# Attention thresholds by DMA and VectorE, squares split over two engines, and the expert scatter moved into the batch loop

## The edit

`taus` is written to memory (`tau_rows`) at the end of `front`, and for each pair of heads read back spread over 104 partitions. VectorE adds it (`shift`). GpSimd does relu and square for the pair's first head, VectorE both in one instruction for the second. Each expert gets a bin of rows in memory; every batch counts its rows (`rank`, `places`) and scatters them with five indirect DMAs. The expert passes lose their loop and the transposes of `up`; ScalarE copies the expert's first weights, the first bias is folded into a max and into the second bias, and the output is stored in pieces. The priorities of the scheduler are other numbers.

```diff
-PRIORITY = {("mid", "pe"): -150, ("mid", "dve"): 225, ("front", "pe"): 100, ...
+PRIORITY = {("front", "act"): 225, ("back", "pe"): 125, "st": 250, "weigh": -275, ...
...
+    def tau_out():
+        wait_read(sp, "taus")
+        for hh in range(2):
+            for c in range(2):
+                r = 32 * (2 * hh + c)
+                sp.dma_start(tau_rows[:, hh, HALF * c:HALF * c + HALF], tauB[r:r + PAIRS, :]).then_inc(tau_written, 16)
+    def tau_in_(p):
+        if p > 1:
+            for hh in range(2):
+                wait_read(sp, ("st", (p - 1) * NT - 1, hh))
+        sp.dma_start(tau_all[:, p % 2]..., tau_rows[p:p + 1]....broadcast_to([TW, 2 * N])).then_inc(tau_in[p % 2], 16)
...
     def square(u, hh):            # GpSimd
         wait_read(pool, ("st", u, hh))
         r = RW[:, (2 * u + hh) % RING_W, :]
+        g.tensor_scalar(r, r, 0.0, None, ALU.max).then_inc(relu_done, 1)
+        pool.wait_ge(relu_done, u + 1)
         g.tensor_tensor(r, r, r, ALU.mult).then_inc(square_done, 1)
+    def scatter():
+        pool.wait_ge(place_ready, 1)
+        pool.wait_ge(xs_ready, 1)
+        for t in range(NT):
+            w = TW if t < NT - 1 else LAST
+            g.indirect_dma_start(out=x_bins, out_offset=bass.IndirectOffsetOnAxis(ap=place_u[0:w, t:t + 1], axis=0),
+                                 in_=xn[0][0:w, t, 0:D], in_offset=None).then_inc(scattered, 16)
...
-                mm(P(keys[hh])[0:TW, c, 0:HALF], kpB[...], qpB[...], start=True, stop=False)
-        for c in range(2):
-            for hh in range(2):
-                r = 32 * (2 * hh + c)
-                last = mm(P(keys[hh])[0:TW, c, 0:HALF], selp[r:r + PAIRS, p, :], tauB[r:r + PAIRS, :], start=False, stop=True)
+                last = mm(P(keys[hh])[0:TW, c, 0:HALF], kpB[...], qpB[...], start=True, stop=True)
...
-    def relu(u, hh):              # VectorE
-        V.tensor_scalar(halves(RW[...]), P(key)[0:TW, :, 0:HALF], 0.0, None, ALU.max).then_inc(READ(key), 1)
+    def shift_(u, hh):
+        dve.wait_ge(tau_in[p % 2], 16 * (p // 2) + 16)
+        V.tensor_tensor(halves(RW[...]), P(key)[0:TW, :, 0:HALF], halves(tau_all[:, p % 2, hh, :]), ALU.add).then_inc(READ(key), 1)
+    def square(u, hh):
+        r = RW[:, (2 * u + hh) % RING_W, :]
+        wait_read(dve, ("st", u, hh))
+        V.scalar_tensor_tensor(r, r, 0.0, r, ALU.max, ALU.mult).then_inc(square1_done, 1)
...
+    for e in range(E):            # setup: the rows ahead of each bin
+        sp.dma_start(x_bins[e * BIN:e * BIN + ROWS, :], ones[:]).then_inc(loaded, 16)
...
-    for n in range(B * NT):       # place block, GpSimd
-        g.indirect_dma_start(out=x_sorted, ..., in_=xall[...], in_offset=None).then_inc(scattered, 16)
...
-        with nc.Fori(0, PASSES) as q:
-            with nc.Block() as block:
+        with nc.Block() as passes:
...
+                for c in range(FC):
+                    last = mm(ps[0][:, i % 2, ROWS * c:ROWS * c + ROWS], w1_now[:, i % 2, 128 * c:128 * c + 128], xtT[:, i % 2, :],
+                              start=True, stop=True)
...
+        V.tensor_tensor(upT[:, i % 2], ps[0][:, i % 2, :]..., minus_c1[:, bass.ds(e * FC, FC)]..., ALU.max).then_inc(upT_ready, 1)
...
+        elif lo + 2 * STORE <= whole and i >= lo + STORE + E + XT_RING:
+            sp.wait_ge(y_added, lo + STORE - 1 + E)
+            sp.dma_start(rows_out[lo * ROWS:(lo + STORE) * ROWS, :]..., y_sum[:, lo:lo + STORE, :]).then_inc(out_stored, 16)
```

More of the change, by code:

```diff
@@ L57 @@
 ROWS = 128
-XT_RING = 3
+XT_RING = 4
+STORE = 8
 BANKS, LOGITS = 6, 3
@@ L167, in work @@
         step(f, DVE, 0.6, "flag", after=[(PE, "check")], ends=["residue"])
-        step(f, "all", 4.0, "more", after=[(DVE, "flag")], takes=[("more", 2)], ends=["more"])
-        step(f, PE, 1.6, "taus", after=[("all", "more"), (PE, "st", 4 * NT - 1)], takes=[("taus", 1)])
-        step(f, ACT_, 1.5, "taus", after=[(PE, "taus"), (PE, "st", 4 * NT - 1)], ends=["taus"])
+        step(f, "all", 2.0, "more", after=[(DVE, "flag")], takes=[("more", 2)], ends=["more"])
+        step(f, PE, 1.6, "taus", after=[("all", "more")], takes=[("taus", 1)])
+        step(f, ACT_, 1.5, "taus", after=[(PE, "taus")], ends=["taus"])
+        step("taus", SP, 1.6, "tau_out", after=[(ACT_, "taus")], lag=2.5)
         step("values", SP, 0.3, "qk_copy", after=[(PE, "st", 4 * NT - 1), (ACT_, "k", PAIRS - 1), (DVE, "q", PAIRS - 1)], lag=9.0)
@@ L188, in work @@
         units = PAIRS * NT
+        for p in range(PAIRS):
+            step("tau_in", SP, 0.4, "tau_in", p, after=[(DVE, "shift", (p - 1) * NT - 1, hh) for hh in range(2)] if p > 1 else (), lag=4.5)
         for u in range(units + 1):
@@ L192, in work @@
                 keys = [("st", u, hh) for hh in range(2)]
[L193 to L197, removed]
+                step(m, PE, 0.87, "st", u, takes=[(key, 2) for key in keys])
+                step(m, DVE, 0.63, "shift", u, 0, after=[(PE, "st", u), (PE, "weigh", u - RING_W // 2), (SP, "tau_in", p)], ends=[keys[0]])
+                step(m, DVE, 0.63, "shift", u, 1, after=[(PE, "st", u), (PE, "weigh", u - RING_W // 2), (SP, "tau_in", p)], ends=[keys[1]])
+                step(m, POOL, 2.2, "square", u, 0, after=[(DVE, "shift", u, 0)])
+                step(m, DVE, 0.63, "square", u, 1, after=[(DVE, "shift", u, 1)])
             if u > 0:
                 p, jt = divmod(u - 1, NT)
-                step(m, PE, 0.87, "weigh", u - 1, after=[(POOL, "square", u - 1, 1)],
+                step(m, PE, 0.87, "weigh", u - 1, after=[(POOL, "square", u - 1, 0), (DVE, "square", u - 1, 1)],
                      takes=[(("av", p), 2)] if jt == 0 else ())
@@ L246, in work @@
         route(b, 1)
-        step(b, DVE, 1.4, "xs", after=[(DVE, "route", 1)])
         step(b, DVE, 0.4, "OH", after=[(DVE, "route", 1)])
-        step("out", SP, 0.3, "rows_out", after=[(DVE, "xs")], lag=3)
-    return out
-PRIORITY = {("mid", "pe"): -150, ("mid", "dve"): 225, ("front", "pe"): 100, ("front", "act"): 200, ("back", "pe"): 50, ("values", "pe"): -150,
-            "st": 300, "weigh": -250, "o": 275, "v1": 175, "tanh": -250, "sums": -75}
+        step(b, DVE, 0.8, "xs", after=[(DVE, "route", 1)])
+        step(b, PE, 0.4, "rank", after=[(DVE, "OH")], takes=[("rank", 1)])
+        step(b, DVE, 2.2, "places", after=[(PE, "rank")], ends=["rank"])
+        step(b, POOL, 6.8, "scatter", after=[(DVE, "places"), (DVE, "xs")], lag=3)
+    return out
+PRIORITY = {("front", "act"): 225, ("back", "pe"): 125, "st": 250, "weigh": -275, "tanh": 75, "same shape": -50, "k": -275,
+            "y": -275, "quad": -200, ("route", "pe"): -200, "form": -100, ("front", "dve"): -275, "stats": -150,
+            ("back", "act"): -175, "square": -300, "turn": 225, "eval": 300, "gate": 275}
 SHAPE = {"eval": "half rows", "st": "half rows", "weigh": "half columns", "quad": "quarter columns", "sims": "quarter columns",
@@ L488, in fusion_kernel @@
         xnT.append(cut(BACK + 4 * N * TH_RING, D, T))
[L490 to L495, removed]
+        c2_s, y_sum = cut(0, ROWS, E, D), cut(E * D, ROWS, SORTED, D)
+        at = E * D + SORTED * D
+        over, gt, part, own = [cut(at + E * a, 128, E, n) for a, n in ((0, SORTED), (SORTED, PP), (SORTED + PP, PP), (SORTED + 2 * PP, PP))]
+        w1_now = cut(at + E * (SORTED + 3 * PP), 128, 2, FC * 128)
         xt = xb[:, 0:XT_RING * D].rearrange("p (a c) -> p a c", a=XT_RING)
         xtT, y_row = [xb[:, (XT_RING + i) * D:(XT_RING + i + 2) * D].rearrange("p (a c) -> p a c", a=2) for i in (0, 2)]
[L498 to L505, removed]
+        upT = xb[:, (XT_RING + 4) * D:(XT_RING + 4 + 2 * FC) * D].rearrange("p (a c n) -> p a c n", a=2, c=FC)
+        tables = xb[:, (XT_RING + 4 + 2 * FC) * D:]
+        tile_no = tables[:, 0:SORTED]
+        pair_no, pair_e, pair_t, pair_lo, pair_hi, pair_at, mask, real = [tables[:, SORTED + PP * i:SORTED + PP * i + PP] for i in range(8)]
+        assert SORTED + 8 * PP <= RES * RES - (XT_RING + 4 + 2 * FC) * D
         total = sb("total", [128, E])
@@ L513, in fusion_kernel @@
         shift = sb("shift", [128, E])
-        over = cut(at + SORTED * D + B * NT * D, 128, E, SORTED)
+        turned_sum = sb("turned_sum", [128, E])
         row_no = sb("row_no", [128, 1])
[L516 to L522, removed]
+        e_tab = sb("e_tab", [1, PP], I32)
+        t_tab = sb("t_tab", [1, PP], I32)
+        at_tab = sb("at_tab", [1, PP], I32)
+        end_tab = sb("end_tab", [1, E], I32)
         ps = [ctx.enter_context(nc.psum_tensor(f"ps{i}", [128, 2, 512], F32)) for i in range(4)]
@@ L534, in fusion_kernel @@
         xn_ready = [sem(f"xn_ready{i}") for i in range(4)]
-        tau_ready, square_ready, ks_ready, taus_in = sem("tau_ready"), sem("square_ready"), sem("ks_ready"), sem("taus_in")
+        tau_ready, square_ready, ks_ready, tau_written = sem("tau_ready"), sem("square_ready"), sem("ks_ready"), sem("tau_written")
+        relu_done, square1_done = sem("relu_done"), sem("square1_done")
```

(162 more changed lines are left out.)

269 lines of the change are left out of this document (94 added, 175 removed).

## What the kernel has to compute

```python
h = tok(x); h = concat([h, txt], axis=1)
h = h + attn(ln(h))       # 8 heads, entmax15: p = square(max(z - tau, 0)), tau per row
h = h + moe(ln(h))        # 8 experts, two per token
h = h + tanh_attn(ln(h))  # e = exp(tanh(q_i + k_j + bt) @ Wa), 518 x 518 x 64 tanh
h = h + routed_ffn(ln(h)) # 8 experts, one per token; rows of all 16 batches sorted by expert:
    # xs = xf * pmax; y = relu(xs @ W1[e] + b1[e]) @ W2[e] + b2[e]; return out_tok[argsort(routes)]
```

## Baseline

| what | value |
|---|---|
| time, median of 3 runs | 5711.81 us (5700.87 to 5711.87) |
| the profiled execution's own time, its span | 5735.75 us, 5734.0 us |
| TensorE busy | 5071.7 us (88%) |
| ScalarE busy | 3824.9 us (67%) |
| VectorE busy | 3159.0 us (55%) |
| GpSimd busy | 1198.3 us (21%) |
| DMA, mean | 21 GB/s |

### Profiler output for the unedited kernel

How to read it: one execution, slowest core, us unless ns; L and a number is a source line. 1 busy time by engine, 2 the same in 40 slices (tenths; PEclk the granted TensorE clock), 3 DMA queues, 4 the chain that set the end, 5 groups by cost and what they waited for, 6 DMA issues and landing times. The chain is left out here.

```text
span 5734.0 us, 114280 instructions
## 1 busy us (share of the span) xinstructions
PE 5071.7 (88%) x44079; PEld 3099.1 (54%) x44079; DVE 3159.0 (55%) x9310; ACT 3824.9 (67%) x6225; POOL 1198.3 (21%) x989
## 2 busy tenths in 40 slices
PE   5798999999999999999999999999999999976076
PEld 2355565646565555656564656555565656552044
DVE  4556574757565665656475756566565647320233
ACT  1215868687785968686868778595858686868022
POOL 2212213040312131220304031213122030300500
PEclk8579999999999999999999999999999999987588
DMA  2000000000000000000000000000000000010401
GB/s 86 16 16 16 16 6 30 5 16 18 18 16 20 16 20 16 20 16 6 31 5 16 18 18 16 20 16 20 16 20 16 6 31 5 2 34 1 108 20 47
DMA packets 69876, 120.97 MB, mean 21 GB/s; under 512 B 10959, under 2 KB 55867, under 8 KB 62907
## 3 DMA queue, kind: packets, MB, share of 16 engines
q1 hardware_dynamic: 66235, 109.02, 5.8%
q0 software_dynamic: 3072, 4.27, 0.3%
HBM read 62.16 MB, written 17.01 MB: 14 GB/s over the span
## 5 line engine op out<-in xcount | busy, mean ns | idle before, releaser
L1260 ACT ACTIVATE arena<-K,Q 128x518 f32<-128x518 f32 x4160 | 2683.4, 719 | 334.8 <-PE ps L1142 212.2
L1142 PE MATMUL ps<-arena,wasel 128*32 128x259 f32 x16640 | 1162.0, 402 | 83.2 <-ACT arena L1260 76.6
L1436 DVE BATCH_NORM_STATS2 tally<-arena 104x6 f32<-104x259 f32 x2560 | 918.9, 417 | 492.4 <-ACT arena L1207 491.8
L1207 ACT ACTIVATE arena<-ps,ntau 104x518 f32<-104x518 f32 x1280 | 816.5, 690 | 463.0 <-PE ps L901 376.9
L811 POOL TENSOR_TENSOR arena<-arena 104x518 f32<-104x518 f32 x640 | 739.7, 1177 | 1343.8 <-DVE arena L1544 1342.1
L1142 PEld LDWEIGHTS ps<-arena,wasel 128*32 128x32 f32 x16640 | 468.4, 112 | 664.2 <-issue 244.8
L901 PE MATMUL ps<-arena 64*104 64x259 f32 x5120 | 752.7, 412 | 83.6 <-ACT arena L1207 49.2
L1544 DVE TENSOR_SCALAR arena<-ps 104x518 f32<-104x518 f32 x640 | 416.3, 692 | 537.4 <-PE ps L1046 533.6
L901 PEld LDWEIGHTS ps<-arena 64*104 64x104 f32 x5120 | 423.7, 172 | 381.1 <-issue 255.3
L796 POOL TENSOR_TENSOR rstd<-vare,neg_half 104x5 f32<-104x5 f32 x64 | 75.1, 1173 | 2456.8 <-DVE vare L1353 2456.8
L1118 PE MATMUL ps<-w,arena 128*104 128x128 f32 x5120 | 581.7, 273 | 0.0
(11 more groups left out here) (261 smaller groups left out, 4485.0 us busy)
## 6 DMA issues: line engine op xcount, KB each, us to landing
xb<-in_x SPq DMA_DIRECT2D x17, 2048.0 KB, 7.8
arena<-arena SPq DMA_DIRECT2D x32, 1040.0 KB, 5.8
xb<-x_sorted SPq DMA_DIRECT2D x72, 64.0 KB, 1.8
x_rows<-xn SPq DMA_DIRECT2D x16, 260.0 KB
arena<-x_rows SPq DMA_DIRECT2D x1, 4160.0 KB
w<-in_L_ffn_W SPq DMA_DIRECT2D x2, 2048.0 KB, 8.5
w<-in_L_ffn_W SPq DMA_DIRECT2D x16, 256.0 KB, 6.9
out<-arena SPq DMA_DIRECT2D x1, 4096.0 KB, 16.0
```

The costliest lines, as they stand in the source:

```text
L1142: last = mm(ps[LOGITS][32 * g:32 * g + 32, c, 0:HALF], wasel[:, m, :], th[:, n % TH_RING, N * g + HALF * c:N * g + HALF * c + HALF], start ...
L1207: A(halves(R[:, n % RING_R, :]), P(key)[0:TW, :, 0:HALF], ACT.Relu, bias=ntau[:, hd, t:t + 1]).then_inc(READ(key), 1)
L1260: made = A(th[:, n % TH_RING, N * g:N * g + N], K2[:, 0:N], ACT.Tanh, bias=Q2[:, i:i + 1])
L1436: last = V.bn_stats(tally[:, hh, t, c, :], R[:, slot, HALF * c:HALF * c + HALF])
```

## On the chip

New time over old: 0.9613, so faster.

The changed kernel takes 5488.89 us (median of 4 runs, 5484.09 to 5497.96); the kernel before, measured beside it, 5707.28 us (4 runs). The ratio is 0.9613, 95% interval 0.9597 to 0.9629: 218 us faster. The prediction was 5353 us, 359 us faster, with a range from 5260 to 5450; the time lies 39 us above it. The traced execution of the kernel before ran 28 us above its median and the changed kernel's 3 us above, so the two traces differ by 243.7 us where the medians differ by 218.

A forecast was written before the change was run, and what follows sets the result against it. TensorE was taken to set the pace in the batch loop. Gains of 208 us (batches), 105 (scatters), 43 (expert passes) and 8 (store), less 5 (setup), sum to 359 us, so 5353 us, range 5260 to 5450.

The forecast's parts named there:

- the 208 forecast: Batch bodies: 13 us a batch gained over 16 batches, 208 us in all.
- the scatters: Behind the last batch: of a 128 us stretch of 80 scatters with TensorE and ScalarE idle, about 105 us gained.
- the passes: Expert passes at the end: 58 us of filling and barriers, of which one filling stays, so 43 us gained.
- the store: Final output store: its 17 us becomes mostly overlapped, 8 us gained.
- The setup's 5 us: Setup ahead of the batches: it gains eight writes, 5 us lost.
- the first paragraph's: Batch loop: TensorE, busy 294.55 of 309.60 us, sets the pace; longer work on other engines off the order costs nothing.
- the 15.3 us a batch of the threshold matmuls: Batch loop: removing the threshold matmuls takes 244.2 us off TensorE over 16 batches, 15.3 us a batch.
- the thresholds' way through memory and the longer chain: Batch loop: thresholds through memory at the iteration's start and a tile's longer chain take 2 us a batch back.
- The strongest way to slower: Batch loop: two passes added in series per tile pair reach TensorE, 341 us lost, 5902 us; slower given 0.03.

## Looking back

### Why the prediction was right in its direction and wrong in its size

The kernel became faster by 218 us mainly because the serial stretch behind the last batch got shorter. Before, 80 indirect DMAs ran there while TensorE and ScalarE stood still, the experts ran in four loop passes that each filled and drained, and one large store ended it: 412.0 us from the last batch to the end. Now it takes 239.3 us, and the last batch ends 9.4 us later for its own scatter. That is 163 us, by stages of the two traces that follow each other; no run isolated it. The stretch is steady: from the first scatter to the end it took 382.3 to 382.9 us in four traces of kernels that have it as before. The prediction failed on the batches, which gave about 60 us of the 208 forecast.

**The tail was right.** Forecast were 105 us for the scatters, 43 us for the passes and 8 us for the store, 156 in all; the traces show 110, 40 and 13. The passes stayed bound by VectorE's chain of steps: a pair still took 2.7 us (its first step starts at 5404.72, 5407.45 and 5410.22 us), 72 pairs in 212.8 us. The setup's 5 us came as said.

**The batches were wrong, and the step that failed is the first paragraph's: what shortens TensorE shortens the iteration.** From it the prediction took the 15.3 us a batch of the threshold matmuls almost whole, 13 us for each of 16 batches. It rested on the iteration's mean, TensorE 95% busy and ScalarE 76%. With the threshold matmuls alone taken out of the kernel before, 101 us came off where 16 batches x 15.3 us = 244 us were expected: TensorE's busy time fell by 12 us an iteration and the iteration by 6.0 (310.6 to 304.7 us, means of 14). The mean hid two regimes. In the stretch that held those matmuls ScalarE was already at 92% (18.46 of 20 us), and it ran full (20.00 of 20 us) once they were gone; the room that the mean showed lay at the iteration's end, where the experts run and ScalarE did 3.01 of 20 us. TensorE's wait for ScalarE's tanh rose from 0.5 to 6.1 us an iteration. Cutting every fourth tanh to half its columns in the kernel before left the iteration as it was, and doing so together with the matmuls' removal took 10.1 us off instead of 6.0. The Trainium skill says, in "Perfetto Trace Analysis", section "Optimization Strategy", that a kernel can have several regimes in which the most contended engine changes; the trace without the threshold matmuls agrees: ScalarE leads in that stretch (20.00 us to TensorE's 18.60 of 20), TensorE over the whole iteration (282.57 to 233.83 of 304.70).

**The changed kernel's loop lost the gain in another way.** Its order of work is new. TensorE was busy only 11.3 us less an iteration, not 15.3, and idle 5.2 us more where the prediction allowed 2 for the thresholds' way through memory and the longer chain. So 6.2 us came off instead of 13 (6.8 by the mean of 14 iterations, 95.5 us in all). The two waits that grew most lie at the seam of two iterations: 4.5 us for the last norm and 3.4 us for the first scores. One part of that is shown to be on the path: with two of the five scatters put behind the norm's power on GpSimd, 18 us came off (5470.41 us). The prediction counted the scatters as work of an engine far below TensorE and did not ask what stands behind them in GpSimd's order. The other 2.7 us of the norm's wait match the matmuls of the values that no longer fill the gap, which was read from the traces and not tried.

**The batches outside the loop gave nothing.** The prediction gave them 13 us a batch as well. In the traces the bodies ahead of the loop took 497.8 us and now 505.1, those behind it 441.2 and now 453.3, 9.4 of which are the last batch's scatter. Why they did not shorten was not tried.

**What the prediction feared did not cost much, as far as it was tried.** The strongest way to slower was the two passes in series, VectorE's and GpSimd's. With VectorE's square left out only 8 us came off (5481.06 us), less than the spread of the runs. GpSimd's added pass was not taken out; TensorE waited 1.3 us an iteration for its squares.

**What stays open.** In the changed kernel the shorter tanh took 0.7 us off an iteration, and cutting the first threshold load of a batch from 421 to 4 KB took nothing off (5488.70 us). TensorE's late start at the head of an iteration (3.7 us behind ScalarE) went when 32 or 64 needless transposes ahead of the loop moved TensorE's code, but waits for GpSimd and VectorE took its place, and the time was no shorter (5509.81 and 5499.64 us). So none of these alone holds the rest of the missing gain; that the fixed order of steps on five engines does, each taking up what another frees, fits these runs but was not shown.

### What to carry to other kernels

Before a saving on the busiest engine is counted in full, read the busy shares in slices of the stretch that holds it: a second engine at 92% there can take back much of the saving, whatever its mean. Where work moves to an idle engine, look at what stands behind it in that engine's order, above all at the seam of an iteration. A serial stretch, in which the other engines do nothing, gave back here what was taken from it (163 us, 156 forecast), and was the safer place to look for time.

### What the runs showed of the hardware

GpSimd's relu, one input, took 1.50 us on 104x518 float32 where its square, two inputs, took 1.05 us in an undisturbed stretch (means 1594 and 1235 ns):

```profile
918.07 1.05 POOL L839 TENSOR_TENSOR arena<-arena 104x518 f32<-104x518 f32 x1
919.59 1.50 POOL L837 TENSOR_SCALAR arena<-arena 104x518 f32<-104x518 f32 x1 [0.46 <-DVE arena L1585]
```

One square took 5.92 us while VectorE ran two products of two operands in 5.66 us (timeline of the changed kernel):

```profile
857.66 5.66 DVE L1363 TENSOR_TENSOR arena<-arena,xb 128x1764 f32<-128x1764 f32 x2
858.91 5.92 POOL L839 TENSOR_TENSOR arena<-arena 104x518 f32<-104x518 f32 x1
```

The Trainium skill, in "SBUF — State Buffer", section "SBUF: two separate sides", has VectorE instructions with two SBUF inputs and GpSimd's take a port pair in turn, for a whole instruction. These rows agree: the square ended at 864.83 us, 1.5 us after the second product. Over the trace the 12 squares that ran beside such a product took 5.6 us on average, the other 308 took 1.07.

After each of the 13 jumps back of the loop TensorE's first matmul came 3.3 to 4.0 us behind GpSimd's first copy in the changed kernel (at one seam 3.7 us behind ScalarE, 1157.29 and 1153.62 us). Once 32 or 64 needless transposes ahead of the loop had moved its code, it came 0.1 us behind ScalarE (1158.36 and 1158.25; 1152.26 and 1152.16).
